# Where the first adapter's number is read from, and which queue loads the ids and batch 0's rows

## The edit

SP reads `ids0`'s first entry straight from DRAM into a register, and so neither loads `ids0` nor waits for it before its first weights. `ids0` goes to ScalarE's queue, as does row tile 0 of x, ahead of tile 1. `ids1` moves from the head of ScalarE's queue to SP's, behind SP's four loads of first rows. SP waits for `ids0` to have landed only before it reads the adapter of stage 1. ScalarE's code behind the lines of the diff is unchanged: it waits for `ids0` before its first weight loads, and for `ids1` after its x-block issues and before its first weight cast (`round_first`).

```diff
-            sp.dma_start(held[0:1, 0, :], ids0).then_inc(ids_landed[0], 16)
-            load_first_x(sp, 0)
-            sp.wait_ge(ids_landed[0], 16)
-            adapter = adapter_of(sp, 0)
+            adapter = sp.value_load(ids0[0:1, 0:1], min_val=0, max_val=A0 - 1)
             for part in range(2):
                 load_first_rows(sp, EVEN, adapter, part)
+            sp.dma_start(held[0:1, 1, :], ids1).then_inc(ids_landed[1], 16)
             sp.wait_ge(first_x_landed[0], 16)
...
             load_x_blocks(sp, EVEN, 1, x_blocks_landed[1])
+            sp.wait_ge(ids_landed[0], 16)
             adapter = adapter_of(sp, 1)
...
-            act.dma_start(held[0:1, 1, :], ids1).then_inc(ids_landed[1], 16)
-            load_first_x(act, 1)
+            act.dma_start(held[0:1, 0, :], ids0).then_inc(ids_landed[0], 16)
+            for i in range(ROWS):
+                load_first_x(act, i)
             act.wait_ge(primer_ready, 1)
```

## The computation

```python
# x: (8, 256, 1024)  L0_cond_weight: (16, 1024, 1024)  L1_cond_weight: (8, 1024, 1024), all fp32
x = x + jnp.einsum('bij,bkj->bik', x, L0_cond_weight[itok_B_1_14])
x = x + jnp.einsum('bsi,boi->bso', x, L1_cond_weight[itok_B_3_7])
return x
```

## The kernel as it stood

| | before |
|---|---|
| time, median of 3 | 370.29 us (370.04 to 370.49) |
| profiled execution | 370.38 us |
| its span | 368.7 us |
| granted clock of TensorE | 1.0 |
| PE / PEld busy | 98% / 80% |
| POOL / DVE / ACT busy | 82% / 72% / 46% |
| DMA | 99.77 MB, mean 271 GB/s |
| chain that ended last | PE 95%, DMA 3%, DVE 1% |

### Profiler output for the unedited kernel

One profiled execution on the slowest core, in us unless ns is written; L12 is line 12 of the kernel. 1 busy time (PEld: TensorE's weight loads), 2 busy tenths in 40 slices (PEclk: granted clock), 3 DMA queues, 4 the chain that ended last, 5 costly groups with the idle time before them and its releaser, 6 DMA issues.

```text
span 368.7 us, 5127 instructions
## 1 busy us (share of the span) xinstructions
PE 361.7 (98%) x1595; PEld 294.6 (80%) x1596; DVE 266.3 (72%) x335; ACT 169.8 (46%) x203; POOL 304.0 (82%) x139
## 2 busy tenths in 40 slices
PE   7899999999999999999999999999999999999996
PEld 3488888888888888888888888888888888888884
DVE  2878959596597959779595976959598695968811
ACT  3455446453355445454454635446364454535520
POOL 1379799995899898988988888898888899798870
PEclk9999999999999999999999999999999999999999
DMA  7999999999999999999999999999999999981111
GB/s 204 336 346 332 299 348 348 338 264 307 376 295 271 263 364 332 283 268 303 365 269 236 279 301 342 264 259 263 303 341 264 250 290 285 222 187 57 57 57 57
DMA packets 92098, 99.77 MB, mean 271 GB/s; under 512 B 5044, under 2 KB 85940, under 8 KB 92084
## 3 DMA queue, kind: packets, MB, share of 16 engines
q1 hardware_dynamic: 47682, 51.92, 51.0%
q10 hardware_dynamic: 44402, 47.72, 47.7%
HBM read 82.84 MB, written 8.39 MB: 247 GB/s over the span
## 4 chain that ended last, share of the span: by engine, by line
PE 95%; DMA 3%; DVE 1%; ACT 0%; SPq 0%; issue 0%
PE acc L481 95%; DMA raw<-weights 2%; DVE w_lo L268 0%; ACT w_hi L352 0%; DVE turned L261 0%; DMA held<-ids 0%; SPq L120 0%; DVE kept L292 0%; SPq L142 0%
## 5 line engine op out<-in xcount | busy, mean ns | idle before, releaser
L456 POOL TENSOR_TENSOR w_lo<-turned,w_hi 128x1024 fp32r<-128x1024 f32 x125 | 298.4, 2408 | 39.6 <-ACT w_hi L348 39.3
L348 ACT CAST w_hi<-turned 128x1024 fp32r<-128x1024 f32 x125 | 131.6, 1055 | 158.3 <-PE acc L481 92.0
L481 PE MATMUL acc<-w_hi,a_hi 128*128 128x512 f32 x512 | 199.3, 389 | 1.4 <-DVE w_lo L268 1.4
L481 PE MATMUL acc<-w_hi,a_lo 128*128 128x512 f32 x512 | 199.2, 389 | 0.0
L481 PE MATMUL acc<-w_lo,a_hi 128*128 128x512 f32 x512 | 199.2, 389 | 0.0
L254 DVE STREAM_TRANSPOSE turned<-raw 128x1024 f32<-128x1024 f32 x125 | 148.1, 1213 | 3.4 <-POOL w_lo L456 2.4
L481 PEld LDWEIGHTS acc<-w_hi,a_hi 128*128 128x128 f32 x512 | 96.1, 188 | 21.7 <-issue 1.8
L481 PEld LDWEIGHTS acc<-w_lo,a_hi 128*128 128x128 f32 x512 | 96.1, 188 | 20.1
L481 PEld LDWEIGHTS acc<-w_hi,a_lo 128*128 128x128 f32 x512 | 96.1, 188 | 19.9
L292 DVE TENSOR_TENSOR kept<-acc,kept 128x512 f32<-128x512 f32 x64 | 41.3, 686 | 83.5 <-PE acc L481 83.5
L356 ACT CAST a_hi<-a_turned 128x512 fp32r<-128x512 f32 x64 | 36.9, 581 | 20.8 <-DVE a_turned L279 16.2
(11 more groups left out here) (10 smaller groups left out, 3.0 us busy)
## 6 DMA issues: line engine op xcount, KB each, us to landing
raw<-weights SPq DMA_DIRECT2D x62, 512.0 KB, 13.5
raw<-weights ACTq DMA_DIRECT2D x62, 512.0 KB, 11.1
out<-kept SPq DMA_DIRECT2D x15, 512.0 KB, 15.7
kept<-x ACTq DMA_DIRECT2D x5, 1024.0 KB, 17.3
blocks<-kept SPq DMA_DIRECT2D x64, 64.0 KB, 7.7
blocks<-kept ACTq DMA_DIRECT2D x64, 64.0 KB, 9.9
blocks<-x ACTq DMA_DIRECT2D x14, 256.0 KB, 11.1
blocks<-x SPq DMA_DIRECT2D x14, 256.0 KB, 12.0
```

Source lines behind the costliest of these rows:

```text
L348: nc.scalar.copy(w_hi[:, u % RING, :, :], turned[:, u % RING, :, :]).then_inc(w_hi_ready, 1)
L456: nc.gpsimd.tensor_tensor(w_lo[:, slot, :, :], turned[:, slot, :, :], w_hi[:, slot, :, :].bitcast(F32), ALU.subtract).then_inc(w_lo_ready, 1)
L481: done = pe.matmul(acc[h][i][:, :], rows, weights[:, u % RING, t, :], start=tile == 0 and rows is hi and weights is w_hi, stop=tile == TIL ...
```

## Timing with the edit

Run time went up by 0.56%.

| | before | after |
|---|---|---|
| time, median of 11 each | 370.29 us (370.04 to 371.48) | 372.40 us (371.10 to 374.74) |
| ratio, 95% interval | | 1.0056 (1.0036 to 1.0077) |
| profiled execution | 370.38 us | 373.44 us |
| its span | 368.7 us | 371.7 us |
| first weight cast of ScalarE | 12.18 us | 13.83 us |

The changed kernel is slower by 0.56%, or 2.1 us. Its times also spread more: seven executions with a mean granted clock of 0.999 or 1.0 took 371.10 to 373.44 us (median 371.79 us), four with a mean of 0.995 took 373.50 to 374.74 us. Executions disturbed from outside are left out of every ratio, though not of the medians, so that a ratio is not the quotient of two medians; the profile of one experiment (ids1 moved alone) is of such an execution, and only its first 24 us are read.

The account below looks back on a forecast made before the run. The prediction took TensorE's unbroken 348.46 us of products from 16.95 us as the bound, so only their start could move. It added 0.8 us for a later first weight cast: 370.3 + 0.8 = 371.1 us, range 369.9 to 372.4 us.

Parts of the forecast that it names:

- ScalarE had nothing to spare before its first weight cast: ScalarE's start: its x-block issues end at 11.58 us, 0.60 us ahead of its first weight cast at 12.18 us.
- the read of the adapter's number from DRAM: SP's start: the register read takes about 1.35 us (assumed), so SP's weights start half a microsecond sooner.
- The gain: VectorE's release: SP's second load of part 0 lands earlier than 11.66 us, giving at most 0.7 us.
- The size of the cast's delay: ScalarE's first weight cast, at 12.18 us before, moves by 0.4 to 1.6 us; 0.8 us taken.
- the x-block issues: On ScalarE ahead of its first weight cast: they come later with row tile 1, by 0.4 to 1 us.
- tile 1's lateness: ScalarE's queue: row tile 1 of x, landing at 6.26 us before, comes 0.4 to 1 us later.
- ids1: Behind SP's four weight loads: lands at about 13.6 us in today's order, 12 to 13 us with an earlier start.
- A later start passes to the end one for one.: TensorE's products: 348.46 us in one piece without a stop, so any shift of their 16.95 us start reaches the end unchanged.

## Review

### Why the prediction was right, and where it was not

**The main cause.** ScalarE's first weight cast comes late, and with it the first product: 1.64 us of the 3.0 us by which the profiled execution grew. The change puts two things in ScalarE's way ahead of its first weight cast, and either is enough. Its two x-block loads, issued just before, are held up longer, with both row tiles of x ahead of them on its DMA queue instead of one (the issues took 2.73 us instead of 1.96 us and ended at 13.23 us instead of 11.58 us); and ids1, which it waits for next, now lies behind 1 MB of SP's weights. The first cast slid from 12.18 to 13.83 us and the first product from 16.95 to 18.59 us. With row tile 0 alone moved to ScalarE's queue the kernel took 373.43 us (ratio 1.0051), with ids1 alone moved behind SP's weights 374.33 us (1.0064), and with the full change 372.40 us (1.0056): the two overlap, and their costs don't add. With the wait for ids1 moved out of the changed kernel's start the loss stayed (1.0072); with the issues moved behind the first casts as well the median fell from 373.43 to 371.88 us, and in the profile the first product came at 17.03 us. So the cause is shown for the profiled start. Over the executions with full clock it is half of the loss: 2.0 us with ids1's wait moved alone, 1.0 us with the issues moved too. The cause of the other 1.0 us is open.

**Which way, and where.** The prediction was slower, 371.1 us with a range of 369.9 to 372.4 us, because ScalarE had nothing to spare before its first weight cast. That was right: before the change the cast at 12.18 us followed the end of ScalarE's issues by 0.60 us, in which it reads the next adapter's number, and VectorE's first turn was done at 12.15 us; in the changed kernel the same 0.60 us stand between 13.23 and 13.83 us. The time was right only just: 372.40 us is the upper end of the range, and 2.1 us were lost where 0.8 us had been forecast. Right too was the read of the adapter's number from DRAM: about 1.35 us assumed, 0.86 + 0.47 = 1.33 us measured, SP's weights out half a microsecond sooner, and no gain from it. The gain failed for one more reason than the prediction gave: it had VectorE busy until 10.9 us as the limit, while the limit became ScalarE's own second load of part 0, which slid from 10.6 to 12.3 us, with the second row tile ahead of it on the same queue.

**The size of the cast's delay.** The prediction took 0.8 us, from a range of 0.4 to 1.6 us; 1.65 us was measured. The term that was mis-sized is the x-block issues. The prediction let them move with row tile 1 (0.4 to 1 us; 0.87 us in the profile) but kept their length. An issue's length isn't fixed: the pair took 1.0 to 3.7 us ahead of the first cast, and 0.33 us each when issued at 12.60 and 15.11 us, after more of the earlier loads had landed. Nor was tile 1's lateness what counts. With tile 0 alone moved, row tile 1 wasn't late at all (6.05 us against 6.26 us), and the issues still ended at 13.11 us; in three variants of the changed kernel with the same order of loads it landed at 6.21, 6.44 and 6.68 us, so the 0.87 us of the profile came in the forecast range partly by luck. In the Trainium skill, the page DMA: Bandwidth & Descriptors, section Issuing engines are not separate DMA queues, says that spreading DMAs over several engines saves only the sequencer time of starting them, "which is usually small relative to the DMA itself". Here, with tile 0 alone moved, it was 3.69 us of ScalarE's stream for two loads of 256 KB that landed some 12.6 us after their issue, and the cast behind them paid for it.

**ids1.** Forecast to land at 12 to 13 us, or 13.6 us at worst. With ids1 alone moved it landed at 13.74 us, 8.71 us after its issue, against 1.35 us for ids0 at the head of a queue; with more warm-up matmuls in the changed kernel it landed at 13.71 us and held the first cast until 14.29 us. In the profile of the changed kernel the issues held the cast, and ids1's landing doesn't show. The Trainium skill, DMA: Bandwidth & Descriptors, section Queues, rings and completion order, states that each DMA engine takes descriptors in ring order; by that rule a tiny load inherits what is ahead of it, and the trace agrees.

**"A later start passes to the end one for one."** This step failed. The profiled execution lost 1.64 us before the first product and 1.4 us more behind it, of which 1.1 us is one wait of TensorE for GpSimd at 93 us, where ScalarE's DMA issues held its stream until 89.7 us (86.6 us before) and its casts and GpSimd's remainders came late behind them. In other executions the clock took a further share. With row tile 0 alone moved TensorE had been idle for 3.1 us before the first product, with the register read alone for 3.45 us; both profiles show the granted clock at 0.5 (1.2 GHz) from 20 to 22 us, worth 1.7 and 1.5 us. Four of the 11 executions of the changed kernel had that lower mean clock, 8 of 46 of the kernel before, and one of 10 when eight more warm-up matmuls shortened the idle time; but so had 4 of 11 with the ids1 wait and the issues both moved, whose profile has 1.50 us of idle time, so these counts settle nothing on their own. The Trainium skill, TensorE: Matmul & The Clock Gate, section What's actually happening, says that "the default state is throttled, and activity releases the throttle"; the fall behind the long idle stretches agrees with it, though the length of the idle time alone doesn't decide: the changed kernel with ids1's wait moved had 2.79 us of it in its profile and no fall, the kernel with ids1 alone moved 2.37 us and a clock of 0.5 from 20 to 22 us.

### What to carry to other kernels

A compute engine that also issues DMAs can pay for its queue's backlog in its own stream: keep such issues off the stretch between its last free moment and its first critical instruction, and wait for a value only where it is first used. A few bytes that somebody waits for go at the head of a queue, never behind a megabyte. When two waits end near each other, removing one alone says little; remove both. And one profile is one execution: read it beside the spread of the times.

### What the runs showed of the hardware that was not expected

- A register read from DRAM took 0.86 + 0.47 us as the first instruction of SP, and 3.19 + 1.73 us when it came 0.85 us later, behind the issue of a 512 KB load. The runs don't tell whether the transfer in flight or the moment made it slow.
- The issue of the same two 256 KB loads took 1.01, 1.02, 1.96, 2.73, 2.74, 3.38 or 3.69 us, as one pair ahead of the first cast in seven kernels; issued one by one at 12.60 and 15.11 us they took 0.33 us each, although four earlier loads of ScalarE's queue were still on their way at 12.60 us.
- Both row tiles through one queue need not be late: tile 1 landed at 6.05, 6.21, 6.44, 6.68 and 7.13 us in five kernels that load both through ScalarE's, and at 6.26 us in the kernel before, with one on each.
